# Splitting v's low-rank factors from the other three in the prologue of an attention and mixture-of-experts kernel

## The diff under test

The A factor of v alone is loaded by ScalarE's queue, widened, turned and evicted ahead of the first weight. The other three are loaded by SyncE's queue behind x tile 1, widened (the new letter w) behind the first weight, and turned behind V tile 0. The three A, v's bias and k's B share one semaphore, `second_ld`. The second weight and x tiles move ahead of B's loads in SyncE's queue, and the psum banks of the A factors are others.

```diff
--- before.py
+++ after.py
@@ -129,7 +129,7 @@
 LAST_SMAX = smax_uses(1)[-1]
 PRO_USES = smax_uses(1) + smax_uses(2, 0, 4) + [("mrow",)] + smax_uses(2, 4, EARLY[0])
 V_FIRST = 11
-FIRST_ORDER = "AAAAB xx WWWW B V x WW V x WW B V x WW V x WW V x B V x V V".replace(" ", "")
+FIRST_ORDER = "AB xx WWWW w V AAAB V x WW V x WW B V x WW V x WW V x B V x V".replace(" ", "")
 PROJECTED = 7 + 4 * (2 * NG - 2)
 PRO_ORDER = ("vvvv a vm vm vm vm a wm pm pmm pm pm s vm vmm q vm vm a wm vm s vmm vm "
              "vm a pm pmm pm pm wm mm s q vm vm vmm vm a wm m s r pmm pmm pmm pmm q")
@@ -374,7 +374,7 @@
 
     def a_bank(n):
 
-        return bank[(7, 6, 3, 2)[n]]
+        return bank[(7, 4, 5, 3)[n]]
 
     def w_bank(k):
 
@@ -418,7 +418,11 @@
         def load_b(m):
 
             for r in range(0, RSTACK, RANK):
-                sp.dma_start(lora_b[r:r + RANK, m], Bm[m]).then_inc(sem("b_ld"), 16)
+                sp.dma_start(lora_b[r:r + RANK, m], Bm[m]).then_inc(sem("second_ld" if m == W_ORDER[1] else "b_ld"), 16)
+
+        def load_a(m):
+
+            sp.dma_start(lora_c[:, m], Am[m].rearrange("(p c) r -> p c r", c=DC)).then_inc(sem("second_ld"), 16)
 
         def load_w(n):
             if n >= 2:
@@ -446,17 +450,20 @@
         load_x(0, 1)
         load_w(0)
         load_x(1, 2)
+        for m in W_ORDER[1:]:
+            load_a(m)
+        sp.dma_start(bv_bc[:], bias[2].rearrange("(o d) -> o d", o=1).to_broadcast([P, D])).then_inc(sem("second_ld"), 16)
         load_w(1)
-        for m in W_ORDER[1:]:
-            load_b(m)
+        load_b(W_ORDER[1])
+        load_x(2, 4)
         for m in (1, 0):
             sp.dma_start(bcol[:, m:m + 1],
                          bias[m][0:P].rearrange("(p o) -> p o", o=1)).then_inc(sem("qk"[m] + "_ld"), 16)
-        load_x(2, 4)
-        sp.dma_start(bv_bc[:], bias[2].rearrange("(o d) -> o d", o=1).to_broadcast([P, D])).then_inc(sem("bv_ld"), 16)
+        load_b(W_ORDER[2])
         load_x(4, 6)
         load_w(2)
         load_x(6, 8)
+        load_b(W_ORDER[3])
         store_w(1)
 
 
@@ -844,8 +851,12 @@
 
 
         pe.wait_ge(sem("const"), 2)
-        for n in range(4):
+
+        def turn_a(n):
+
             pe.wait_ge(sem("a_wide"), n + 1)
+            if n:
+                pe.wait_ge(sem("w_lo"), DC)
             for c in range(DC):
                 mm = nc.tensor.transpose(a_bank(n)[0:RSTACK, c * P:(c + 1) * P],
                                          lora_a[:, W_ORDER[n], c].rearrange("p g r -> p (g r)")[:, 0:RSTACK], ident[:])
@@ -865,8 +876,8 @@
                 dst = w_bank(k)
                 if k >= DC:
                     pe.wait_ge(sem("w_lo"), k - 1)
-                elif k >= 2:
-                    pe.wait_ge(sem("a_lo"), 4)
+                if k == DC + 1:
+                    pe.wait_ge(sem("a_lo"), 3)
                 for oc in range(DC):
                     nc.tensor.matmul(dst[:, oc * P:(oc + 1) * P], w_raw[n % 2][:, oc, dc * P:(dc + 1) * P],
                                      ident[:], start=oc == 0, stop=False, is_transpose=True)
@@ -879,6 +890,8 @@
                 pe.wait_ge(sem(f"x_ld{t % 8}"), t // 8 * 16 + 16)
                 if t in (2, 3):
                     pe.wait_ge(sem("w_lo"), DC)
+                if t == 3:
+                    pe.wait_ge(sem("a_lo"), 4)
                 if t >= 4:
                     pe.wait_ge(sem("x_lo"), t - 3)
                 turn(bank[t % 4], xin[t % 8]).then_inc(sem("x_t"), 1)
@@ -887,8 +900,6 @@
 
             if 0 in quarters:
                 pe.wait_ge(sem("x_lo"), t + 1)
-                if t == 0:
-                    pe.wait_ge(sem("a_lo"), 2)
                 if t >= 2:
                     pe.wait_ge(sem("v_done"), t - 1)
             for dc in quarters:
@@ -900,9 +911,12 @@
             if DC - 1 in quarters:
                 mm.then_inc(sem("v_mm"), 1)
 
-        x, k, t = 0, 0, 0
+        x, k, t, na = 0, 0, 0, 0
         for w in FIRST_ORDER:
-            if w == "x":
+            if w == "A":
+                turn_a(na)
+                na += 1
+            elif w == "x":
                 turn_x(x, x + 1)
                 x += 1
             elif w == "W":
@@ -1298,7 +1312,12 @@
         def b_factor(n):
 
             m = W_ORDER[n]
-            ac.wait_ge(sem("b_ld" if n else "b_ld_first"), 16 * (RSTACK // RANK) * (3 if n else 1))
+            if n == 0:
+                ac.wait_ge(sem("b_ld_first"), 16 * (RSTACK // RANK))
+            elif n == 1:
+                ac.wait_ge(sem("second_ld"), 16 * (3 + 1 + RSTACK // RANK))
+            else:
+                ac.wait_ge(sem("b_ld"), 16 * (RSTACK // RANK) * 2)
             ACTV(bs[0:RSTACK, m], lora_b[0:RSTACK, m], ACT.Identity).then_inc(sem("b_hi"), 1)
 
         def weights(n, start=0, stop=DC):
@@ -1316,10 +1335,10 @@
             for t in range(start, stop):
                 turned(t // 4, t % 4, bank[t % 4], ("x_t", 0), "x_hi")
 
-        for m in W_ORDER:
-            ac.dma_start(lora_c[:, m], Am[m].rearrange("(p c) r -> p c r", c=DC)).then_inc(sem("lora_ld"), 16)
+        m = W_ORDER[0]
+        ac.dma_start(lora_c[:, m], Am[m].rearrange("(p c) r -> p c r", c=DC)).then_inc(sem("lora_ld"), 16)
         for r in range(0, RSTACK, RANK):
-            ac.dma_start(lora_b[r:r + RANK, W_ORDER[0]], Bm[W_ORDER[0]]).then_inc(sem("b_ld_first"), 16)
+            ac.dma_start(lora_b[r:r + RANK, m], Bm[m]).then_inc(sem("b_ld_first"), 16)
         ac.wait_ge(sem("zeros"), 1)
         ACTV(nm[:, 0:1], zeros[:, 0:1], ACT.Copy)
         x, k, na, nb = 0, 0, 0, 0
@@ -1571,10 +1590,14 @@
 
 
         ve.wait_ge(sem("as_zero"), 1)
-        ve.wait_ge(sem("lora_ld"), 16 * 4)
-        for m in W_ORDER:
+        ve.wait_ge(sem("lora_ld"), 16)
+
+        def widen(m):
+
             nc.vector.tensor_copy(lora_a[:, m, :, :, 0:RANK],
                                   lora_c[:, m].unsqueeze(2).to_broadcast([P, DC, 3, RANK])).then_inc(sem("a_wide"), 1)
+
+        widen(W_ORDER[0])
 
         def a_factor(n):
 
@@ -1627,9 +1650,11 @@
             elif w == "W":
                 weights(k // DC, k % DC, k % DC + 1)
                 k += 1
+            elif w == "w":
+                ve.wait_ge(sem("second_ld"), 16 * (3 + 1 + RSTACK // RANK))
+                for m in W_ORDER[1:]:
+                    widen(m)
             elif w == "V":
-                if t == 0:
-                    ve.wait_ge(sem("bv_ld"), 16)
                 make_v(t)
                 t += 1
 
```

## The computation

```python
def lora_linear(x, W, b, Bm, Am):          # Bm: (16, 512), Am: (512, 16)
    out = jnp.einsum('bld,od->blo', x, W) + b
    upd = jnp.einsum('blr,or->blo', jnp.einsum('bld,rd->blr', x, Bm), Am)
    return out + SCALING * upd             # SCALING = 8 / 16
...
q = _split(lora_linear(x, Wq, bq, Bq, Aq))
k = _split(lora_linear(x, Wk, bk, Bk, Ak))
v = _split(lora_linear(x, Wv, bv, Bv, Av))
attn = jax.nn.softmax(jnp.einsum('bhqd,bhkd->bhqk', q, k) * SCALE, axis=-1)
out = ...                                  # attn @ v, heads joined
return lora_linear(out, Wo, bo, Bo, Ao)
...
x = _layernorm(x + attention(x))
x = _layernorm(x + moe(x) + shared_ffn(x))
```

## Where the time went without the edit

| what | value |
| --- | --- |
| time, median of 3 runs | 1045.18 us (1044.88 to 1047.03) |
| profiled execution's own time | 1044.16 us |
| its span | 1042.5 us |
| TensorE busy | 1012.6 us, 97% of the span |
| VectorE busy | 723.2 us, 69% |
| ScalarE busy | 555.7 us, 53% |
| TensorE's share of the chain of waits | 82% |

### One profiled run, no edit

One profiled execution on the slowest core, in us unless ns is written; L12 is line 12 of the kernel. 1 busy time (PEld: TensorE's weight loads), 2 busy tenths in 40 slices (PEclk: granted clock), 3 DMA queues, 4 the chain that ended last, 5 costly groups with the idle time before them and its releaser, 6 DMA issues.

```text
span 1042.5 us, 16142 instructions
## 1 busy us (share of the span) xinstructions
PE 1012.6 (97%) x5570; PEld 729.1 (70%) x5570; DVE 723.2 (69%) x1206; ACT 555.7 (53%) x970; POOL 546.1 (52%) x309
## 2 busy tenths in 40 slices
PE   6999999999999999999999989999999999999995
PEld 5877565555655656566446568788899999998884
DVE  4549878988888888888887468624666666663164
ACT  4321566666666766666665653523466666663126
POOL 2200689989898998989989832272000000004500
PEclk9999999999999999999999999999999999999998
DMA  9953533526237160423631465352577777775604
GB/s 272 323 152 131 127 87 76 133 56 155 69 87 177 47 166 12 112 72 81 176 120 60 123 204 176 125 166 61 133 214 228 224 221 230 213 219 107 93 1 161
DMA packets 162181, 145.74 MB, mean 140 GB/s; under 512 B 42481, under 2 KB 125681, under 8 KB 161856
## 3 DMA queue, kind: packets, MB, share of 16 engines
q1 hardware_dynamic: 154720, 128.62, 44.3%
q0 software_dynamic: 6656, 15.93, 5.5%
q10 hardware_dynamic: 736, 0.30, 0.1%
HBM read 84.70 MB, written 35.67 MB: 115 GB/s over the span
## 4 chain that ended last, share of the span: by engine, by line
PE 82%; DVE 6%; DMA 4%; ACT 3%; issue 3%; SPq 1%; ACTq 0%; DVEq 0%
PE bank L832 17%; PE bank L990 13%; PE bank L938 11%; PE bank L1003 11%; PE bank L926 8%; PE bank L1140 8%; PE bank L1048 4%; PE bank L898 3%; PE bank L1015 3%; DMA raw<-in_L_ffn_W_dram 2%; PE bank L839 1%; DVE w2lo L1792 1%; DVE sa L1799 1%; PE bank L1117 1%; DVE mx L1651 1%
## 5 line engine op out<-in xcount | busy, mean ns | idle before, releaser
L1380 ACT ACTIVATE prob<-bank 128x512 f32<-128x512 f32 x512 | 289.7, 598 | 147.8 <-PE bank L990 125.5
L761 POOL TENSOR_TENSOR psum<-psum,prob 128x1024 f32<-128x1024 f32 x156 | 367.4, 2396 | 0.0
L1651 DVE TENSOR_REDUCE mx<-bank 128x1 f32<-128x512 f32 x512 | 322.8, 679 | 55.4 <-PE bank L938 54.5
L990 PE MATMUL bank<-Qs,Ks 97*128 97x512 f32 x512 | 202.3, 419 | 1.1 <-DMA Qs<-mrow 0.9
L938 PE MATMUL bank<-Ks,Qs 96*128 96x512 f32 x512 | 182.1, 404 | 2.0 <-DMA Qs<-plane_qhi 1.2
L990 PEld LDWEIGHTS bank<-Qs,Ks 97*128 97x128 f32 x512 | 96.0, 188 | 85.1 <-issue 41.4
L811 POOL DMA_DIRECT2D oe_d<-oe_sb x16 | 8.8, 548 | 228.2 <-ACT oe_sb L1517 227.2
L1003 PE MATMUL bank<-prob,V 128*32 128x512 f32 x1024 | 123.1, 597 | 0.0
L938 PEld LDWEIGHTS bank<-Ks,Qs 96*128 96x128 f32 x512 | 96.8, 189 | 33.2 <-issue 6.6
L926 PE MATMUL bank<-xThi,Wsl 128*128 128x512 f32 x256 | 99.9, 398 | 0.8 <-DVE plane_klo L1641 0.8
L761 POOL TENSOR_TENSOR psum<-prob,prob 128x1024 f32<-128x1024 f32 x32 | 75.9, 2391 | 45.2 <-PE bank L1015 35.8
(11 more groups left out here) (257 smaller groups left out, 2079.7 us busy)
## 6 DMA issues: line engine op xcount, KB each, us to landing
raw<-in_L_ffn_W_dram SPq DMA_DIRECT2D x120, 256.0 KB, 3.6
Ks<-plane_khi SPq DMA_DIRECT2D x64, 128.0 KB, 2.8
Qs<-plane_qhi SPq DMA_DIRECT2D x64, 128.0 KB, 2.3
raw<-in_L_ffn_sw_dram SPq DMA_DIRECT2D x30, 256.0 KB, 3.7
xin<-in_L_attn_x_dram SPq DMA_DIRECT2D x16, 256.0 KB, 5.5
v_d<-v_sb POOLq DMA_DIRECT2D x16, 256.0 KB, 3.7
Ks<-plane_klo SPq DMA_DIRECT2D x32, 128.0 KB, 2.6
Qs<-plane_qlo SPq DMA_DIRECT2D x32, 128.0 KB, 2.3
```

What stands on the lines that cost most here:

```text
L761: po.tensor_tensor(psum[:, pr], (prob[0] if kc == 1 else psum)[:, pr], prob[kc % RING][:, pr], ALU.add).then_inc(sem("sum_done"), 1)
L990: nc.tensor.matmul(score_at(v, i), Ks[v.b][0:97, hh, kc * P:(kc + 1) * P], Qs[v.b][0:97, hh, v.hf * HALF:(v.hf + 1) * HALF], start=True, s ...
L1380: ACTV(prob[kc % RING][:, hh, :], score_at(v, i), ACT.Exp, scale=SCALE).then_inc(sem("exp_done"), 1)
L1651: ins = RED(mx[(hf + ahead) % 2][:, 4 * hh + qt, part:part + 1], src, AX.X, ALU.max)
```

## Measured

New time over old: 1.0040, so close to no change.

The changed kernel took 1049.18 us (median of 29 runs), the kernel before beside it 1044.84 us: a ratio of 1.0040, 95% interval 1.0031 to 1.0049. It is slower, by 4.3 us.

A forecast was written before the change was run, and what follows sets the result against it. Loads, then from about 9 us TensorE's order of work, were taken to bound the opening stretch; -4.6 us start + 2.7 us late factors = -1.9, taken as -2.1 us: 1043.1 us, range 1041.3 to 1045.0.

The forecast's parts named there:

- The step that failed: TensorE, from the first W quarter to 48 us: the chain of waits stays there, so the earlier start is kept.
- those factors' evictions: Behind V tile 0: some 4 us on ACT and VectorE should hide behind V tile 1 (2.8 us) and x tile 2.
- The size of the start: First W transpose on TensorE: about 10.3 us, 4.6 us earlier, with v's B landing near 9.0 us.
- The forecast net: Start 4.6 us earlier, less 2.7 us for turning three factors behind V tile 0: -1.9 us, taken as -2.1 us.
- The slow pace at TensorE's start: First transposes, 0.226 against 0.11 us: falls on x and W, late factors take 1.4 us, sum stays about the same.
- The rival named for the other side: Shared wait ends after 20 us, not about 13; VectorE's widening stalls V 2 and W 4: 1047.5 us; slower given 0.08.

## Looking back

### Why the prediction was wrong

**Main cause.** The change was forecast to save 2.1 us and cost 4.3 us (1049.18 us against 1044.84 us). The cause is the order of work behind the first V tile. The new order turns each x tile directly in front of the V tile that needs it, where the old one turned it one V tile earlier. From the start of turning an x tile to its V tile are 0.45 us on TensorE, 0.61 us on ScalarE, 0.70 us on VectorE and the handovers, 1.85 us. TensorE can now fill the 1.40 us behind its own part only with two W quarters (1.34 us), or, in the last two rounds, with nothing; and a V tile behind such a wait takes 3.06 us in the chain in place of 2.79 us. In the traces a round goes from 4.57 us to 4.91 us four times and from 3.24 us to 4.91 us twice: 4 x 0.34 + 2 x 1.67 = 4.7 us. Shown from both sides: the old kernel with nothing but this lead taken away took 1048.66 us beside 1044.01 us (ratio 1.0044, 1.0028 to 1.0060), and the changed kernel with nothing but the lead restored took 1043.92 us beside 1044.01 us (0.9997, 0.9986 to 1.0009).

**The step that failed.** The prediction carried the gain at the start to the end unreduced: "From there the chain of waits stays on TensorE to 48 us, so a shift of that start should be kept to the end." That was true of the old order. Under the new one the chain leaves TensorE in every round from 22 to 52 us, and from the end of V 0 and the A factors to the first projection it takes 32.26 us in place of 27.56 us: 4.70 us that the sum put at nothing. The prediction took the new one as the old with three A factors moved, and asked only whether those factors' evictions would hide; it never paired each V tile with its x tile. The evictions did hide: V 1 and x tile 2 followed the factors without a wait.

**The size of the start.** The first W quarter was put at 10.3 us, 4.6 us earlier than before, by v's B landing near 9.0 us. In five profiles of kernels with this start it began at 10.88 to 11.71 us, each time 0.1 us behind the low part of v's B; B reached ScalarE at 9.44 us in the changed kernel and at 10.26 us in the kernel with the order restored. X tile 1 landed at 9.0 to 9.7 us, not at 8, but was turned before B was ready and was no limit, as predicted. The forecast net was -4.6 + 2.7 = -1.9 us. In the changed kernel it was -4.06 for the earlier start, +1.31 for the three late A factors and +1.75 for the slower W quarters, -1.00 us. With the order restored the projection began 0.56 us after the old kernel's, no gain in that profile; its median does not exclude a gain of 1 us.

**The slow pace at TensorE's start.** The prediction expected it to fall on x and W and to leave the sum at 2.7 us. It fell there, and the sum was 3.06 us in the changed kernel and 3.78 us with the order restored: v's factor, two x tiles and three to four W quarters ran at half pace, in place of the 16 transposes of A, with waits of 0.34 and 0.70 us between them in the changed kernel and 0.99 and 0.87 us with the order restored. W took 4.63 us and 5.35 us against 2.88 us, while the later A factors took 1.31 us against 2.7. The Trainium skill, in "TensorE: Matmul & The Clock Gate", section "The HAM clock gate (the "warmup" mystery)", says that the array's clock is gated to half when the engine has been idle. The durations agree: in the changed kernel a transpose took 0.21 to 0.27 us in the first three quarters and 0.11 us in the fourth, and where TensorE had worked since 1.7 us the first quarter's four took 0.63 us in place of 1.09 us and the others 0.11 us each. The windows view does not show it: its granted clock reads 1.00 in this stretch, so the half pace is read from the durations alone.

**The rival named for the other side.** It gave 1047.5 us, should the one wait for three A, v's bias and k's B end so late (after 20 us) that VectorE's widening stalls the V tiles. The direction was right, the mechanism was not: the three factors were widened from 16.8 us on, before V 0 ended at 18.3 us, and the slowdown vanished with the shared semaphore in place (1043.92 us).

### What to carry to other kernels

When a string or a list gives the order of work for several engines, write out old and new with the number of each tile, and compare for every consumer how far ahead its producer stands; one consumer moved forward shifts the distance of all that follow. The price of a lost lead is the hop through the other engines less what still stands between, and what the consumer takes longer behind a wait (0.27 us a V tile here), so it is highest in the rounds with the least filler. And a busy share of 97% in both kernels says nothing about 4 us; read the chain of the stretch.

### What the runs showed of the hardware that was not expected

- A prologue that ends sooner need not give a sooner end. Two kernels whose prologue ended 2.7 and 2.9 us earlier than that of the same kernel without the extra transposes had medians of 1044.33 and 1044.49 us against 1043.92 us (the kernel before took 1043.97, 1044.01 and 1044.01 us beside them). In one profile two idle stretches of TensorE of 0.76 and 0.63 us, ended by nothing that the profile shows, took part of it; they were missing in the other. The Trainium skill, in "Runtime: NRT & Kernel Launch", section "Instruction fetch mechanics", says that a taken branch can leave the fetched instructions and stall the engine; no run here shows that this is the cause.
- The granted clock fell around 612 us, where TensorE had worked only 1.5 to 1.7 of the 5 us from 605 to 610 us. How long it stayed low differed between executions: 0.66 from 610 to 615 us and 1.00 behind it in the kernel with the order restored, 0.50 and then 0.86 from 615 to 620 us in the one with 33 extra transposes at the start.
- The landing of the same first loads moved between executions: x tile 1, issued at the same 2.41 us, landed at 9.02 us in the changed kernel and at 9.67 us in the one with the order restored, and v's B, which set the start of the first W quarter, reached ScalarE at 9.44 and 10.26 us. A gain of 1 us at the start is of the same size.
